# Expert stage of a two-layer decoder: fp32 gate and up products written as three products of rounded values and remainders

**Profile.** One profiled execution on the slowest core, in us unless ns is written; L12 is line 12 of the kernel. 1 busy time (PEld: TensorE's weight loads), 2 busy tenths in 40 slices (PEclk: granted clock), 3 DMA queues, 4 the chain that ended last, 5 costly groups with the idle time before them and its releaser, 6 DMA issues. The chain is left out here.

```text
span 1911.3 us, 26133 instructions
## 1 busy us (share of the span) xinstructions
PE 1762.1 (92%) x8373; PEld 1045.1 (55%) x8373; DVE 1259.9 (66%) x2937; ACT 990.1 (52%) x2600; POOL 641.4 (34%) x821
## 2 busy tenths in 40 slices
PE   7999978899998988989889999999769999999997
PEld 5565544455454554555446555666455666566553
DVE  2686589889999999998411211322467888886665
ACT  4335689999999999996231111112332333233220
POOL 2000065555767666676400001000543223312100
PEclk9999989999999999999899999999889999999999
DMA  6248841122223222223653344331421201200000
GB/s 221 75 171 276 263 119 56 51 67 67 81 66 97 65 75 91 61 83 134 205 172 110 120 141 146 110 110 55 154 83 39 72 23 50 50 15 14 11 12 22
DMA packets 164071, 183.29 MB, mean 96 GB/s; under 512 B 19652, under 2 KB 143803, under 8 KB 162912
## 3 DMA queue, kind: packets, MB, share of 16 engines
q1 hardware_dynamic: 157792, 165.46, 27.2%
q0 software_dynamic: 6144, 16.18, 2.8%
HBM read 119.01 MB, written 63.18 MB: 95 GB/s over the span
## 5 line engine op out<-in xcount | busy, mean ns | idle before, releaser
L926 POOL TENSOR_SCALAR xa_probs<-xa_probs,xa_small 128x512 f32<-128x512 f32 x512 | 345.6, 691 | 213.1 <-DVE xa_small L1090 213.1
L999 ACT ACTIVATE xa_probs<-xa_ps_s,xa_small 128x512 f32<-128x512 f32 x512 | 364.2, 754 | 15.7 <-DVE xa_small L1096 14.6
L1096 DVE TENSOR_REDUCE xa_small<-xa_ps_s 128x2 f32<-128x1024 f32 x256 | 309.2, 1209 | 20.3 <-PE xa_ps_s L1376 19.8
L1389 PE MATMUL xa_ps_t<-xa_ident,xa_probs 128*128 128x128 f32 x2048 | 301.9, 281 | 11.8 <-ACT early L758 4.9
L1389 PEld LDWEIGHTS xa_ps_t<-xa_ident,xa_probs 128*128 128x128 f32 x2048 | 227.3, 141 | 142.0 <-ACT early L758 45.3
L2702 PE MATMUL ta_ps_e<-late,ta_x5T 128*128 128x512 f32 x512 | 235.8, 594 | 1.4 <-DVE ta_acc L2425 1.4
L1376 PE MATMUL xa_ps_s<-xa_k,xa_q 96*128 96x512 bf16 x496 | 149.8, 383 | 44.7 <-ACT xa_probs L999 44.4
L1681 ACT ACTIVATE ex_hid<-ex_ps_g 128x512 f32<-128x512 f32 x64 | 38.2, 597 | 254.3 <-PE ex_ps_u L1882 254.3
L1781 DVE TENSOR_TENSOR ex_hid<-ex_hid,ex_ps_u 128x512 f32<-128x512 f32 x64 | 44.0, 688 | 188.7 <-ACT ex_hid L1681 188.7
L2425 DVE SCALAR_TENSOR_TENSOR ta_acc<-ta_ps_e,ta_gate,ta_acc 128x256 f32<-128x256 f32 x256 | 123.6, 483 | 67.3 <-PE ta_ps_e L2702 60.8
L2702 PEld LDWEIGHTS ta_ps_e<-late,ta_x5T 128*128 128x128 f32 x512 | 93.9, 189 | 96.8 <-issue 83.3
(11 more groups left out here) (414 smaller groups left out, 3038.1 us busy)
## 6 DMA issues: line engine op xcount, KB each, us to landing
scratch_qk_parts<-front_w_all SPq DMA_DIRECT2D x16, 768.0 KB, 5.7
xa_q<-scratch_qk_parts SPq DMA_DIRECT2D x186, 64.0 KB
xa_k<-scratch_qk_parts SPq DMA_DIRECT2D x186, 64.0 KB
scratch_buf<-late SPq DMA_DIRECT2D x8, 1024.0 KB, 5.3
early<-in_L_ffn_Wg SPq DMA_DIRECT2D x16, 512.0 KB, 5.9
early<-in_L_ffn_Wu SPq DMA_DIRECT2D x16, 512.0 KB, 6.2
early<-in_L_ffn_Wd SPq DMA_DIRECT2D x16, 512.0 KB, 6.8
ex_xs<-scratch_buf SPq DMA_DIRECT2D x16, 512.0 KB, 5.4
```

Source lines behind the costliest of these rows:

```text
L926: ins = pool.tensor_scalar(probs[n % NP][:, t, :], probs[n % NP][:, t, :], rinv[n % 2][:, t:t + 1], 1.0, ALU.mult, ALU.mult)
L999: ins = act.activation(probs[n % NP][:, t, :], ps_s[j][:, t % 2, :], ACT.Exp, bias=nmax[n % 2][:, t:t + 1], accum_out=rsum[n % 2][:, t:t + 1])
L1096: dve.tensor_reduce(nmax[n % 2][:, 2 * j:2 * j + 2], ps_s[j][:, :, :], AX.X, ALU.max, negate=True).then_inc(max_up, 1)
L1389: ins = pe.transpose(ps_t[t % 2][:, i * P:(i + 1) * P], probs[m % NP][:, i, t * P:(t + 1) * P], ident[:, :])
```

**Old kernel.**

| | us | share of the span |
|---|---|---|
| median of three executions | 1912.47 | |
| profiled execution, span | 1911.3 | |
| TensorE busy with matmuls (PE) | 1762.1 | 92% |
| VectorE busy (DVE) | 1259.9 | 66% |
| ScalarE busy (ACT) | 990.1 | 52% |
| GpSimd busy (POOL) | 641.4 | 34% |

**Reference program.**

```
buf = jnp.zeros((E, CAPACITY, H), x.dtype).at[e_flat, pos].set(x_rep, mode='drop')
h = _rms(buf, norm_w[:, None, :])
gate = jax.nn.gelu(jnp.einsum('ech,ehf->ecf', h, Wg), approximate=False)
up = jnp.einsum('ech,ehf->ecf', h, Wu)
buf_out = jnp.einsum('ecf,efh->ech', gate * up, Wd) + buf
```

**Change tried.** The row values and the weights of gate and up are each written as a rounded value of type fp32r (`hi`) and an exact remainder (`lo`), and each fp32 product becomes three: hi x hi, lo weights x hi rows, hi weights x lo rows. The down product stays fp32.

ScalarE rounds: the copy of the turned rows writes `xs_hi`, and two new copies of 128 x 1024 write `wg_hi` and `wu_hi` (`weights_hi`). VectorE makes the remainders: `rows_lo` (two instructions of 128 x 512) and `weights_lo` (two of 128 x 1024). The weights of unit m + 1 are split during unit m, after quarters 1 and 2; unit 0's ahead of the loop.

So that the new tiles fit, `early` keeps only the columns that hold the experts' weights, and the rest of the attention stage's buffer becomes a tile `brief` that is given back before the expert stage.

```diff
         r = Room(nc, ctx, "ex")
-        xsT, out = ([r.sb(f"{n}{u}", s) for u in range(2)] for n, s in (("xsT", [P, DH, S]), ("out", [P, T, D])))
+        xs_hi, xs_lo = ([r.sb(f"xs_{n}{u}", [P, DH, S], F32R) for u in range(2)] for n in ("hi", "lo"))
+        wg_hi, wg_lo, wu_hi, wu_lo = ([r.sb(f"{n}{u}", [P, DH, F], F32R) for u in range(2)] for n in ("wg_hi", "wg_lo", "wu_hi", "wu_lo"))
...
+            def weights_hi(m, i):
+                u = m % 2
+                wait(act, w_ld[u], 64 * (m // 2) - 16 * (m == NU - 1))
+                wait(act, gu_up, FT * (m - 1))
+                act.activation((wg_hi, wu_hi)[i][u][:, :, :], (wg, wu)[i][u][:, :, :], ACT.Copy).then_inc(w_hi_up, 1)
...
             turn(0)
+            for i in range(2):
+                weights_hi(0, i)
...
                 for j in range(FT):
                     act.wait_ge(gu_up, FT * m + j + 1)
                     act.activation(hid[m % 2][:, j, :], ps_g[j % 2][:, :], ACT.Gelu).then_inc(gelu_up, 1)
+                    if j in (1, 2) and m + 1 < NU:
+                        weights_hi(m + 1, j - 1)
...
+            def rows_lo(m):
+                u = m % 2
+                dve.wait_ge(xsT_up, m + 1)
+                wait(dve, gu_up, FT * (m - 1))
+                for h in range(DH):
+                    ins = dve.scalar_tensor_tensor(xs_lo[u][:, h, :], ps_t[:, h, :], nw[u][:, h:h + 1], xs_hi[u][:, h, :].bitcast(F32),
+                                                   ALU.mult, ALU.subtract)
+                ins.then_inc(xs_lo_up, 1)
+
+            def weights_lo(m, i):
+                u = m % 2
+                dve.wait_ge(w_hi_up, 2 * m + i + 1)
+                wait(dve, gu_up, FT * (m - 1))
+                hi, lo, w = ((wg_hi, wg_lo, wg), (wu_hi, wu_lo, wu))[i]
+                dve.tensor_tensor(lo[u][:, :, :], w[u][:, :, :], hi[u][:, :, :].bitcast(F32), ALU.subtract).then_inc(w_lo_up, 1)
...
                 for j in range(FT):
                     dve.wait_ge(gelu_up, FT * m + j + 1)
                     dve.tensor_tensor(hid[m % 2][:, j, :], hid[m % 2][:, j, :], ps_u[j % 2][:, :], ALU.mult).then_inc(hid_up, 1)
+                    if j in (1, 2) and m + 1 < NU:
+                        weights_lo(m + 1, j - 1)
...
+                if m < NU - 2:
+                    rows_lo(m + 1)
                 dve.wait_ge(d_up, m + 1)
...
-                pe.wait_ge(xsT_up, m + 1)
+                pe.wait_ge(xs_lo_up, m + 1)
+                pe.wait_ge(w_lo_up, 2 * m + 2)
                 for j in range(FT):
                     wait(pe, hid_up, FT * m + j - 1)
-                    for wt, ps in ((wg[u], ps_g[j % 2]), (wu[u], ps_u[j % 2])):
+                    for hi, lo, ps in ((wg_hi[u], wg_lo[u], ps_g[j % 2]), (wu_hi[u], wu_lo[u], ps_u[j % 2])):
                         for h in range(DH):
-                            ins = pe.matmul(ps[:, :], wt[:, h, j * P:(j + 1) * P], xsT[u][:, h, :], start=(h == 0), stop=(h == DH - 1))
+                            for i, (w, x) in enumerate(((hi, xs_hi[u]), (lo, xs_hi[u]), (hi, xs_lo[u]))):
+                                ins = pe.matmul(ps[:, :], w[:, h, j * P:(j + 1) * P], x[:, h, :], start=(h == i == 0), stop=(h == DH - 1 and i == 2))
```

More of the change, by code:

```diff
@@ L7 @@
 F32 = mybir.dt.float32
+F32R = mybir.dt.float32r
 BF16 = mybir.dt.bfloat16
@@ L642, in load_norm, with stage_attend_route @@
         sp.dma_start(self.nw[m % 2][:, :], a["L0_ffn_norm_wP"][m % E]).then_inc(done, 16)
-def stage_attend_route(nc, a, route_w, route_i, route_s, early, late, k):
+def stage_attend_route(nc, a, route_w, route_i, route_s, early, brief, late, k):
     HU = H0 // 2
@@ L666, in stage_attend_route, with probT @@
         k.attend = r
-        probT = [room[:, :].rearrange("p (j t s) -> p j t s", t=T, s=S) for room in (early, late)]
+        held = [room[:, 0:n * T * S].rearrange("p (j t s) -> p j t s", t=T, s=S) for room, n in ((early, 3), (brief, 5), (late, HU))]
+        def probT(g, hp, t):
+            if g % 2:
+                return held[2][:, hp, t, :]
+            return held[0][:, hp, t, :] if hp < 3 else held[1][:, hp - 3, t, :]
         probs = [r.sb(f"probs{u}", [P, T, S]) for u in range(NP)]
@@ L704, in stage_attend_route @@
         fwd = probs[2][:, 3, 0:D]
-        turned = [early[:, (16 + i) * 2 * DH * P:(17 + i) * 2 * DH * P].rearrange("p (h t q) -> p h t q", h=DH, q=P) for i in range(3)]
+        turned = [brief[:, (4 + i) * 2 * DH * P:(5 + i) * 2 * DH * P].rearrange("p (h t q) -> p h t q", h=DH, q=P) for i in range(3)]
         fo = [probs[3][:, 2 * u:2 * u + 2, :].rearrange("p j (t d) -> p (j t) d", d=D) for u in range(2)]
@@ L753, in copy_tile @@
             eng.wait_ge(t_up, 4 * m + t + 1)
-            dst, src, out = probT[g % 2][:, hp, t, :], ps_t[t % 2][:, :], colsum[g % 2][:, t, hp:hp + 1]
+            dst, src, out = probT(g, hp, t), ps_t[t % 2][:, :], colsum[g % 2][:, t, hp:hp + 1]
             if eng is nc.vector:
@@ L1556, in stage_experts @@
         xs = [r.sb(f"xs{j}", [P, T, D]) for j in range(3)]
-        xsT, out = ([r.sb(f"{n}{u}", s) for u in range(2)] for n, s in (("xsT", [P, DH, S]), ("out", [P, T, D])))
+        xs_hi, xs_lo = ([r.sb(f"xs_{n}{u}", [P, DH, S], F32R) for u in range(2)] for n in ("hi", "lo"))
+        wg_hi, wg_lo, wu_hi, wu_lo = ([r.sb(f"{n}{u}", [P, DH, F], F32R) for u in range(2)] for n in ("wg_hi", "wg_lo", "wu_hi", "wu_lo"))
+        out = [r.sb(f"out{u}", [P, T, D]) for u in range(2)]
         hid = [r.sb(f"hid{u}", [P, FT, S]) for u in range(2)]
@@ L1585, in stage_experts @@
         k.result_st = st
+        w_hi_up, w_lo_up, xs_lo_up = (r.sem(n) for n in ("w_hi_up", "w_lo_up", "xs_lo_up"))
         t_up, xsT_up, gu_up, gelu_up, hid_up, d_up, out_up = (r.sem(n) for n in
@@ L1614, in _ @@
                 if m == NU - 4:
-                    sp.wait_ge(xsT_up, NU - 2)
+                    sp.wait_ge(xs_lo_up, NU - 2)
                     k.load_norm(sp, a, NU - 1, n_ld)
@@ L1777, in _ @@
                 dve.tensor_scalar(first, sg[:, :], 0.999 - 0.9, 0.9, ALU.mult, ALU.add).then_inc(decay_up, 1)
+            rows_lo(0)
+            for i in range(2):
+                weights_lo(0, i)
             for m in range(NU):
+                if m == NU - 2:
+                    rows_lo(NU - 1)
                 for j in range(FT):
@@ L1803, in turn @@
                 pe.wait_ge(ld[m % 3], 16 * (m // 3 + 1))
-                wait(pe, xsT_up, m)
+                wait(pe, xs_lo_up, m)
                 for h in range(DH):
@@ L1824, in m_turn @@
                 pe.wait_ge(m_x3, 1)
-                pe.wait_ge(xsT_up, NU)
+                pe.wait_ge(xs_lo_up, NU)
                 for h in range(DH):
@@ L2824, in decoder @@
         with ExitStack() as inner:
-            early = inner.enter_context(nc.sbuf_tensor("early", [P, H0 // 2 * T * S], F32))
+            early = inner.enter_context(nc.sbuf_tensor("early", [P, 3 * T * S + 2 * DH], F32))
             k.experts(early)
-            stage_attend_route(nc, a, route_w, route_i, route_s, early, late, k)
+            with ExitStack() as passing:
+                brief = passing.enter_context(nc.sbuf_tensor("brief", [P, 5 * T * S], F32))
+                stage_attend_route(nc, a, route_w, route_i, route_s, early, brief, late, k)
             stage_experts(nc, a, route_w, route_i, route_s, k)
```

4 lines of the change are left out of this document (2 added, 2 removed).

**Forecast.** TensorE alone was taken to set the expert stage's time. Late loads and added work gave +8.0 us, clock falls about +10: +18 on the 1911.3 us span, 1929.3, so 1930 us as median; range 1914 to 1946.

**Outcome.** The kernel now needs 1.4% more time.

The changed kernel takes 1943.86 us, the median of four executions (1943.19 to 1944.64); the kernel before took 1913.30 on the same chip (1911.71 to 1916.52). The ratio is 1.0143, with a 95% interval from 1.0118 to 1.0168: slower by 1.4%. The profiled execution spans 1942.9 us, 31.6 more than the 1911.3 of before. The forecast was 1930 us, 18 more than before.

The account below looks back on a forecast made before the run.

Parts of the forecast that it names:

- The most likely case: Main case, chance 0.62: late loads make TensorE wait in units 1 to 13 and its clock often falls; 1930 us.
- The product: Gate and up on TensorE: 48 fp32r products of 0.216 us each, 10.37 us a unit.
- The slow rival: An fp32r product takes as long as an fp32 record, 0.429 us: 2026 us; chance 0.09, whole fp32 included.
- units 14 and 15: Last two expert units: 2 x -3.36 us, less about 0.5 for the rows of unit 15, -6.2 us.
- The chain: Units 1 to 13: landing, rounding, remainder, third multiplication, down product; period 22.0 us against 21.51, +6.5 us.
- The next layer's work: VectorE's `grow` and `combine`, between second and third multiplication, formerly free, now lie on the path: +7.3 us.
- The clock: TensorE idles some 3.1 us in units 1 to 13; its granted clock then falls: about 8.5 x 1.2, +10 us.
- Two units in three: Share of units 1 to 13 taken to have a clock fall, about 8.5 falls.
- The rest of the program, put at 0: Outside the expert stage: `brief` holds what `early` held, in the same order of work; cost 0.
- The start: Ahead of unit 0, two roundings and two remainders come first: +3.8 us; with unit 0's 3.36 back, +0.4.
- The clock holds: Rival, chance 0.20: TensorE waits in the expert stage but its clock stays at full speed; 1920 us.
- The split hides altogether: Rival, chance 0.07: loads land before the second Gelu is over, nothing waits; -50 us, 1862 us.

Follow-up runs that it names:

- e8: e1 with the three products ordered so that two with the same weights follow each other: 1874.31 us, ratio 0.9786.
- e1: Changed kernel with the split of unit m+1 put behind everything unit m needs, no instruction added or removed: 1877.79 us, ratio to before 0.9802.
- e3: Changed kernel plus six extra TensorE products in each of units 1 to 13, made while it would wait: 1935.30 us, ratio 1.0117.
- e10: e3's kernel, with GpSimd's addition in unit 13 made to wait until that unit's four multiplications are over: 1934.35 us, one execution.
- e5: The changed kernel itself, run again unchanged: 1942.03 us, ratio 1.0135.
- e9: Changed kernel, with GpSimd's addition in unit 13 made to wait until that unit's four multiplications are over: 1947.68 us, one execution.
- e7: e1 with unit 0's weights split before ScalarE waits for the stage's first products, remainders ahead of those of the rows: 1874.31 us, ratio 0.9794.
- e6: The same kernel as e3, run once more beside e5: 1932.54 us, ratio 1.0085.
- e2: Changed kernel with SP issuing the four weight loads ahead of the result's store and the load of rows: 1903.81 us, ratio 0.9936.

**Why the prediction was right, and where it was short.**

The direction and the mechanism came out as forecast, and the time inside the range (1914 to 1946), near its upper end. The most likely case was 14 us short. By its steps:

**The product.** Forecast 0.216 us; measured 0.227 (47 of them from 1174.36 to 1185.05), with records of 389 ns. The slow rival, 0.429, is out. (It would have decided from 0.28 us a product, by its own sum, and not from 0.29.) The Trainium skill ("FP8 and Floating Point Precision", TensorE Precision Notes) has true fp32 as four passes through the array and reduced fp32 as a read of the four bytes with truncation. The traces agree with the four passes: the 0.858 us of an fp32 product are 3.8 times 0.227. What the reduced form does with the bytes no run here shows. The 0.011 us beyond the forecast do not come from the change of weights (e8); what they are stays open. Over 48 products they make some 0.55 us, and TensorE's work is 18.71 us a unit (e1) where 18.15 was forecast. In units 1 to 13 this hid in the wait; in units 14 and 15 it did not, and they gave back 4.9 us together, not 6.2.

**The chain.** Unit 8, us from its start:

| step | forecast | measured |
|---|---|---|
| norm weights issued | 4.60 | 4.80 |
| loads landed, rounding starts | 11.3 | 12.06 |
| rounding over | 12.4 | 13.1 |
| remainder over | 13.6 | 14.4 |
| third multiplication over, down starts | 14.3 | 15.0 |
| fourth multiplication over, rest of down | 16.2 | 16.8 |
| next unit | 22.0 | 22.3 |

The steps have the forecast sizes. The start was 0.8 late: the copy of the last result starts 0.38 us into the unit, not 0.20, and this landing took 7.2 us. Without falls the 13 units cost +15.9 us (e3), forecast 6.5 + 7.3 = 13.8. The next layer's work shows where it was put. From the start of the rounding to the next unit e3 takes 10.23 us in each of units 5 to 9, which have none of it, whenever the weights land. In units 10 to 12 it takes 11.28, 11.81 and 11.53, so that work costs 1.05, 1.58 and 1.30 (forecast 1.1, 1.65 and 1.4). `grow` costs 0.3 in units 1 to 3 (forecast 0.43), and in unit 4 it is 0.8 with a remainder that took 1.65. Unit 13 alone is far off: 3.8 us over before instead of 1.9. That is GpSimd's addition beside the remainder, 2.1 us by e10, which the sum did not contain.

**The clock: the step that was mis-sized.** Forecast +10 us, as 8.5 falls of 1.2 us; the traces show 15.1. Ten units had a fall, and in units 7, 11 and 13 the clock stayed at 0.50 twice as long. Counting these twice makes 13 falls, and 1.16 us each: then the price was right and the number wrong. "Two units in three" came from a guess on when the clock falls, and the trace of before held too few cases. Even 13 waits of one kernel don't give a rule: unit 5's 2.36 us was followed by a fall, and unit 6's 2.35 and unit 8's 2.90 were not. Nor is it mere chance: in the three traces with this order (e5 and e9 are the others) the clock fell in unit 5 each time, after waits of 2.27 to 2.64 us, and held in units 6 and 8, after 2.31 to 2.96. What decides stays open.

**The rest of the program, put at 0,** took 4.6 us more after the stage. Most of this isn't the change's: the same kernel's second trace (e5) has 565.1 us there, 1.3 more than before, and all traces here lie between 563.8 and 568.7 without regard to what their expert stage does. The mean granted clock of the first 100 us of that part is 0.88 before, 0.84 in e5 and 0.81 here, in the order of the times. So some 3 of the 31.6 us are this one execution's. Whether the change has a part in the last 1 us stays open: every other trace contains it.

**The start** came out as forecast partly by luck. TensorE's idle time ahead of unit 0 grew from 2.28 to 6.00 us in every trace with this start, near the forecast's +3.8. But the code up to there is the same in nine further runs (all but e7), and they reach unit 0's first product anywhere from 989.0 to 997.6 us. "About 18" for unit 0 contradicts the sum's own 23.29 - 3.36 = 19.9; it took 20.32.

Together, forecast to trace: 13.8 to 15.9, 10 to 15.1, start and unit 0 0.4 to 0.9, units 14 and 15 -6.2 to -4.9, the rest 0 to 4.6; 18 to 31.6.

**The rivals.** "The clock holds" is e3 in the expert stage. Its whole time was forecast as 1920; its medians are 1935.3 and 1932.5 (e6), its fastest execution 1926.2. "The split hides altogether" needed, it said, a landing before 6 us. A landing was not the only way: e1 has it where it was, and hides the split by its place alone. The price given for it, -50 us, was 11 to 12 us too high: by their ratios e1 and e7 gain 38 and 39 us. Some 9 of these are the 16 x 0.56 us by which TensorE's work in a unit is longer than forecast.

**What to carry to other kernels.**

An edit that makes the bounding engine faster is decided by what the helper instructions wait for, and by what stands behind them in the same list. Before adding an instruction that waits for a load, write down when the load lands from the start of the period, and put the instruction behind all that the current period needs; here the same instructions cost 1.4% in one place and gained 2.0% in another. A wait on TensorE costs its own length and, where the clock falls after it, more: look at the granted clock behind every new idle time, and price it from kernels that have it.

**What the runs showed of the hardware.**

**VectorE behind GpSimd.** The remainder reads two operands from SBUF. In three units of the changed kernel it overlapped with a `TENSOR_TENSOR` of GpSimd. Unit 13: GpSimd 1309.35 to 1311.70, remainder from 1309.78 to 1312.78. Unit 4, the 1.65 us:

```profile
1094.44 0.73 POOL L1639 TENSOR_TENSOR late<-late 128x256 f32<-128x256 f32 x1
1094.60 1.65 DVE L1735 TENSOR_TENSOR ex_wu_lo<-early,ex_wu_hi 128x1024 fp32r<-128x1024 f32 x1
...
1335.24 1.22 DVE L1735 TENSOR_TENSOR ex_wu_lo<-early,ex_wu_hi 128x1024 fp32r<-128x1024 f32 x1
...
1335.46 1.87 POOL L1652 TENSOR_TENSOR ex_z<-ex_rows,late 128x384 f32<-128x384 f32 x1 [23.77 <-ACT ex_rows L1707]
```

In units 4 and 13 GpSimd was first, and the remainder ends 1.08 us after GpSimd's end (1095.17 to 1096.25, 1311.70 to 1312.78), as if most of its 1.22 us began only then. In unit 14 VectorE was first and took its usual 1.22; there GpSimd's operation took 1.87 us, where it takes 1.00 in the kernel before. And in e10 the remainder of the rows, with one operand from PSUM, ran beside the same addition at its usual 0.70 each. The Trainium skill states this ("SBUF — State Buffer", SBUF: two separate sides): VectorE and GpSimd share a pair of ports under an exclusive lock; a VectorE operation with two SBUF inputs and a GpSimd operation that reads SBUF exclude each other, and whichever starts first keeps it. All four cases agree, and with it the collision in unit 13 could have been looked for. Not every instruction of GpSimd that starts first holds VectorE up: in unit 8 the second remainder started at 1188.84, while GpSimd issued a gather (1187.30 to 1189.15), and took 1.22.

**Loads behind a store and a load.** In e2 moving the issue of four loads by 1.72 us moved their landing by 2.2. The 0.5 us beyond the issue came with the new order of the loads, the store and the rows; which of them delays the others was not tried apart.

**The first reduced product after fp32 products** has 0.41 us to its successor (1173.95 to 1174.36) where the others have 0.23, in each of units 1 to 13. It costs nothing extra: its record starts only 0.03 us after that of the last down product, where down products follow each other every 0.216. Together the two distances make 0.44, one step of each kind.
